# Load order, adapter layer and table loads ahead of a recurrence, and adapter products around the loop's end

**Profile.** How to read it: one execution, slowest core, us unless ns; L and a number is a source line. 1 busy time by engine, 2 the same in 40 slices (tenths; PEclk the granted TensorE clock), 3 DMA queues, 4 the chain that set the end, 5 groups by cost and what they waited for, 6 DMA issues and landing times.

```text
span 1009.4 us, 112576 instructions
## 1 busy us (share of the span) xinstructions
PE 958.2 (95%) x50964; PEld 794.0 (79%) x50964; DVE 824.3 (82%) x2500; ACT 619.9 (61%) x2798; POOL 185.6 (18%) x390
## 2 busy tenths in 40 slices
PE   5699999999999999999999998699999999999987
PEld 4699999999999999999999994255666666556655
DVE  2377787777877778877787774999999999999993
ACT  2578777777777877877777773334444544344430
POOL 0011111111111111111111111223322222222220
PEclk7899999999999999999999999889999999999999
DMA  6122331300101001010010101001000000011001
GB/s 214 48 85 73 106 102 43 117 26 23 36 26 34 26 23 36 26 34 26 23 36 23 36 26 36 6 1 40 31 23 23 23 23 23 23 33 37 23 23 42
DMA packets 38295, 42.02 MB, mean 42 GB/s; under 512 B 5120, under 2 KB 31232, under 8 KB 37120
## 3 DMA queue, kind: packets, MB, share of 16 engines
q1 hardware_dynamic: 36832, 40.55, 12.8%
q10 hardware_dynamic: 1440, 1.18, 0.4%
HBM read 32.80 MB, written 8.91 MB: 41 GB/s over the span
## 4 chain that ended last, share of the span: by engine, by line
PE 54%; DVE 32%; issue 7%; ACT 4%; DMA 1%; DVEq 1%; ACTq 1%; POOL 0%; POOLq 0%
PE bank L755 30%; PE bank L702 21%; DVE arena L618 10%; DVE wx L630 4%; DVE cx L634 4%; ACT cand_kept L368 2%; DVE cx L643 2%; DVE cx L647 2%; DVE wx L616 2%; DVE cx L639 2%; DVE none_h L555 2%; DVE y L658 2%; DMA bias<-in_bias 1%; PE bank L873 1%; PE bank L844 1%
## 5 line engine op out<-in xcount | busy, mean ns | idle before, releaser
L702 PE MATMUL bank<-x_ahead,wx 128*32 128x64 f32 x12376 | 344.0, 223 | 7.8 <-issue 4.6
L702 PEld LDWEIGHTS bank<-x_ahead,wx 128*32 128x32 f32 x12376 | 238.5, 110 | 8.2 <-issue 8.2
L755 PE MATMUL bank<-none_h,urz 128*32 128x32 f32 x16384 | 205.2, 199 | 4.1 <-issue 0.8
L755 PEld LDWEIGHTS bank<-none_h,urz 128*32 128x32 f32 x16384 | 182.6, 110 | 19.6 <-DVE none_h L555 13.1
L266 POOL TENSOR_TENSOR x<-x_f,h_gx 128x64 f32 x256 | 88.7, 346 | 534.1 <-PE bank L755 533.0
L873 PE MATMUL bank<-x,wl 128*128 (+1 forms) x384 | 179.4, 607 | 0.9 <-DVE rank_rows L597 0.9
L422 ACT ACTIVATE arena<-bank,bl 128x512 f32<-128x512 f32 x96 | 66.0, 687 | 159.6 <-PE bank L873 159.6
L755 PE MATMUL bank<-rh_f,uh 128*32 128x32 f32 x8192 | 150.8, 199 | 7.1 <-DVE rh_f L543 4.0
L873 PEld LDWEIGHTS bank<-x,wl 128*128 128x128 f32 x384 | 71.5, 192 | 81.1 <-issue 79.7
L755 PEld LDWEIGHTS bank<-rh_f,uh 128*32 128x32 f32 x8192 | 122.1, 111 | 9.1 <-DVE rh_f L543 7.0
L555 DVE TENSOR_TENSOR_SCAN none_h<-zero_z,cand_kept 128x64 f32<-128x64 f32 x512 | 121.5, 278 | 8.9 <-ACT cand_kept L368 7.4
(11 more groups left out here) (84 smaller groups left out, 1347.0 us busy)
## 6 DMA issues: line engine op xcount, KB each, us to landing
x_in<-in_x SPq DMA_DIRECT2D x34, 256.0 KB, 2.7
x_ahead<-in_x SPq DMA_DIRECT2D x130, 64.0 KB, 1.8
arena<-in_w SPq DMA_DIRECT2D x8, 1024.0 KB, 5.7
out<-y SPq DMA_DIRECT2D x32, 256.0 KB, 2.5
rank_rows<-in_bias_rows SPq DMA_DIRECT2D x1, 1024.0 KB, 4.8
arena<-scratch SPq DMA_DIRECT2D x64, 16.0 KB
cx<-in_cx SPq DMA_DIRECT2D x1, 768.0 KB, 4.4
wx<-in_wx SPq DMA_DIRECT2D x1, 768.0 KB, 6.7
```

The lines of the kernel that those rows point to most:

```text
L702: mm = pe.matmul(out[32 * j:32 * j + 32], weights(k, j, m), moving(k), start=False, stop=False, tile_position=(0, 32 * j), skip_group_chec ...
L755: mm = pe.matmul(out[32 * j:32 * j + 32], weights(k, j, m), moving(k), start=False, stop=k == 1, tile_position=(0, 32 * j), skip_group_che ...
```

**Old kernel.**

| what | value |
|---|---|
| median of three runs | 1011.36 us |
| the profiled execution's span | 1009.4 us |
| TensorE busy | 958.2 us (95%) |
| VectorE busy | 824.3 us (82%) |
| ScalarE busy | 619.9 us (61%) |
| GpSimd busy | 185.6 us (18%) |
| chain of waits that ended last | PE 54%, DVE 32%, issue 7%, ACT 4%, DMA 1% |
| loop over the steps begins, ends | 17.4 us, about 612.4 us |

**Computes.**

```python
# B, T, D, R = 32, 256, 256, 8; all float32
x = x + L0(cond, x)      # gated recurrence over T
x = x + L1(cond, x)      # leaky recurrence over T
x = x + L2(x, cond)      # gates, then scans over T
x = x + L3(x, cond)      # adapter

def L0_step(h, xz, xr, xh):
    z = sigmoid(xz + h @ U_z + vz); r = sigmoid(xr + h @ U_r + vr)
    return (1 - z) * h + z * tanh(xh + r * h @ U + vh)
def L1_step(h, z_t):
    return tanh(h * (1 - alpha) + sigmoid(h @ Wh.T + z_t @ Wz.T + b) * z_t)
def L2(x, h0):           # forget and input gates, normalized, then cumulative sums and products
    f = sigmoid(x @ W_f + b_f); i = sigmoid(x @ W_i + b_i); ...
def L3(x, ada_emb):
    c = layernorm(ada_emb) * gamma + beta
    h = gelu(c @ W1 + bias1)                     # "the adapter's first layer"
    a1, b1, a2, b2 = split(h @ W2 + bias2, 4)    # "the adapter products", one batch row each
    mid = gelu(x @ base_down + (x @ a2) @ b2)
    return x + (mid @ base_up + (mid @ b1) @ a1)
```

**Modification.** The loads are put in another order and in part on the other queue; the adapter's first layer, its Gelu and a table load for Gelu and for Sigmoid stand ahead of the recurrence; VectorE's start of the L1 state (`second_start`) stands inside the first step; behind the loop two adapter products stand one L1 step later, and the other two stand behind the first six gate products of L2. Cut to its core (comments name the tensors of a list; semaphore declarations are left out):

```diff
@@ loads: sync queue @@
-            for dst, name in WEIGHT_LOADS:                       # urz, uh
-                sp.dma_start(dst[:], io[name]).then_inc(weights_in, 16)
+            sp.dma_start(urz[:], io["urz"]).then_inc(weights_in, 16)
+            sp.dma_start(uh[:], io["uh"]).then_inc(second_in, 16)
             sp.dma_start(x_ahead[:, 1], io["x"][:, STEPS:2 * STEPS]).then_inc(ahead_loaded[1], 16)
+            for dst, name in SECOND_LOADS:                       # wh1, wz1
+                sp.dma_start(dst[:], io[name]).then_inc(second_in, 16)
             for s in range(2):
                 sp.dma_start(x_in[:, s], io["x"][:, s * SLOT:(s + 1) * SLOT]).then_inc(x_loaded[s], 16)
@@ loads: scalar queue (ADAPTER_LOADS now without cond_rows) @@
-            act.dma_start(bias_rows[:], io["bias_rows"]).then_inc(alpha_in, 16)
-            act.dma_start(leak[:], io["alpha"]).then_inc(alpha_in, 16)
+            act.dma_start(cond_rows[:], io["cond_rows"]).then_inc(stats_in, 16)
+            for dst, name in ROW_LOADS:                          # bias_rows, leak
+                act.dma_start(dst[:], io[name]).then_inc(rows_in, 16)
             for dst, name in ADAPTER_LOADS:                      # cond_slab, gamma, beta
                 act.dma_start(dst[:], io[name]).then_inc(adapter_in, 16)
-            for dst, name in SECOND_LOADS:
-                act.dma_start(dst[:], io[name]).then_inc(weights_in, 16)
             for dst, name in HIDDEN_LOADS:                       # w1, bias1
                 act.dma_start(dst[:], io[name]).then_inc(hidden_in, 16)
@@ scalar engine, ahead of the recurrence @@
+            act.wait_ge(ln_step, 3)
+            act.activation(std[:], var_eps[:], ACT.Sqrt).then_inc(std_done, 1)
+            act.activation(idle[:, 0:1], var_eps[:], ACT.Gelu).then_inc(table_done, 1)
+            act.wait_ge(hid_pre, 1)
+            act.wait_ge(hidden_in, 16 * len(HIDDEN_LOADS))
+            for m in range(HALVES):
+                act.activation(hid_f[:, m], pre_hid[:, m * B:(m + 1) * B], ACT.Gelu,
+                               bias=bias1[:, m:m + 1]).then_inc(hid_done, 1)
             act.wait_ge(bits_set, 1)
             act.wait_ge(seeds_ready, 8)
             seed_reset(0)
             seed_keep(0)
             seed_reset(1)
             seed_gate(1)
-            act.wait_ge(ln_step, 3)
-            act.activation(std[:], var_eps[:], ACT.Sqrt).then_inc(std_done, 1)
+            act.activation(idle[:, 1:2], var_eps[:], ACT.Sigmoid).then_inc(table_done, 1)
+            act.wait_ge(table_done, 2)
...
-            def hidden():
-                act.wait_ge(hid_copied, 1)
-                for m in range(HALVES):
-                    act.activation(hid_f[:, m], hid_raw[:, m], ACT.Gelu, bias=bias1[:, m:m + 1]).then_inc(hid_done, 1)
...
-                    if first and u == LAG:
-                        hidden()
@@ vector engine: bn_stats to var_eps now ahead of the wait for the adapter loads and of the seeds;
@@ the seeds from pre_const now behind the transpose into ada_f; then @@
-            dve.wait_ge(hidden_in, 16 * len(HIDDEN_LOADS))
-            dve.wait_ge(hid_pre, 1)
-            dve.tensor_copy(hid_raw[:].rearrange("p h b -> p (h b)"), pre_hid).then_inc(hid_copied, 1)
-            dve.wait_ge(hid_copied, 1)
-            dve.tensor_copy(h1_gx[:, 1, :, :, 0], cond_f[:]).then_inc(h1_done, 1)
+            def second_start():
+                dve.wait_ge(second_in, 16 * len(SECOND_LOADS) + 16)
+                dve.tensor_copy(h1_gx[:, 1, :, :, 0], cond_f[:]).then_inc(h1_done, 1)
...
                     reset_state(n, u)
+                    if first and u == 0:
+                        second_start()
@@ vector engine, behind the loop @@
-            for u in range(LAG):
+            second_gated(TURNS, 0)
+            second_sum(TURNS, 0)
+            for u in range(1, LAG):
                 second_gated(TURNS, u)
                 second_sum(TURNS, u)
-                adapter_rows(u)
-            adapter_rows(3)
+                adapter_rows(u - 1)
...
             forget_unit(0, 0, first=True)
             forget_unit(1, 1)
+            adapter_rows(2)
+            adapter_rows(3)
             scan_unit(0, 0, 0)
@@ tensor engine, ahead of the recurrence @@
             mm.then_inc(const_pre, 1)
+            pe.wait_ge(hidden_in, 16 * len(HIDDEN_LOADS))
+            pe.wait_ge(ada_done, 1)
+            mm = recur(lambda m: pre_hid[:, m * B:(m + 1) * B], lambda k, j, m: w1[:, k, m, j * BLK:(j + 1) * BLK],
+                       lambda k: ada_f[:, k])
+            mm.then_inc(hid_pre, 1)
             pe.wait_ge(ahead_loaded[0], 16)
             pe.wait_ge(wx_in, 16)
             pe.wait_ge(seeded, 3)
...
-            pe.wait_ge(hidden_in, 16 * len(HIDDEN_LOADS))
-            pe.wait_ge(ada_done, 1)
-            for m in range(HALVES):
-                for k in range(HALVES):
-                    mm = pe.matmul(pre_hid[:, m * B:(m + 1) * B], w1[:, k, m], ada_f[:, k],
-                                   start=False, stop=k == 1, skip_group_check=True)
-            mm.then_inc(hid_pre, 1)
-            pe.wait_ge(weights_in, 16 * len(WEIGHT_LOADS + SECOND_LOADS))
+            pe.wait_ge(weights_in, 16)
@@ tensor engine, second_gate @@
-                pe.wait_ge(h1_done, 1)
                 if sums:
                     pe.wait_ge(pre1_done, sums)
+                    pe.sem_inc(sums_seen, 1)
+                pe.wait_ge(h1_done, 1)
@@ tensor engine, behind the loop @@
             pe.wait_ge(hid_done, 2)
+            second_gate(1, T - LAG + 1)
             adapter_rows(0)
-            second_gate(1, T - LAG + 1)
+            second_gate(2, T - LAG + 2)
             adapter_rows(1)
-            second_gate(2, T - LAG + 2)
-            adapter_rows(2)
             pe.wait_ge(pre1_done, T)
             pe.wait_ge(h1_done, 1)
             pe.sem_inc(gate_pre, 1)
-            adapter_rows(3)
...
-            pe.wait_ge(rows_done, 4)
             for unit in range(2):
                 for mat in range(3):
                     gate_product(0, 0, unit, mat, first=True)
+            adapter_rows(2)
+            adapter_rows(3)
             for unit in range(2):
                 for mat in range(3):
                     gate_product(1, 1, unit, mat)
```

More of the change, by code:

```diff
@@ L96, in build_program @@
         ada_f = sb("ada_f", [P, HALVES, B])
-        hid_raw = sb("hid_raw", [P, HALVES, B])
         hid_f = sb("hid_f", [P, HALVES, B])
@@ L130, in build_program @@
         w2_in = [sem(f"w2_in{n}") for n in range(4)]
-        scanned, bits_set, seeds_ready, bias_done, hid_copied = (
-            sem("scanned"), sem("bits_set"), sem("seeds_ready"), sem("bias_done"), sem("hid_copied"))
+        scanned, bits_set, seeds_ready, bias_done = (
+            sem("scanned"), sem("bits_set"), sem("seeds_ready"), sem("bias_done"))
         seeded = sem("seeded")
@@ L136, in build_program @@
         const_pre = sem("const_pre")
-        alpha_in, hidden_in = sem("alpha_in"), sem("hidden_in")
+        rows_in, hidden_in, second_in = sem("rows_in"), sem("hidden_in"), sem("second_in")
+        table_done, stats_in = sem("table_done"), sem("stats_in")
         leak_zero, leak_done = sem("leak_zero"), sem("leak_done")
@@ L152, in build_program @@
         rank_loaded = [sem("rank_loaded0"), sem("rank_loaded1")]
-        pad_done = sem("pad_done")
+        pad_done, sums_seen = sem("pad_done"), sem("sums_seen")
         l2_pre, f_done, i_done, c_done = sem("l2_pre"), sem("f_done"), sem("i_done"), sem("c_done")
@@ L167, in build_program @@
         FIRST_LOADS = [(cond_f, "cond_f"), (cx, "cx")]
-        WEIGHT_LOADS = [(urz, "urz"), (uh, "uh")]
         SECOND_LOADS = [(wh1, "wh1"), (wz1, "wz1")]
-        ADAPTER_LOADS = [(cond_rows, "cond_rows"), (cond_slab, "cond_slab"), (gamma, "gamma"), (beta, "beta")]
+        ROW_LOADS = [(bias_rows, "bias_rows"), (leak, "alpha")]
+        ADAPTER_LOADS = [(cond_slab, "cond_slab"), (gamma, "gamma"), (beta, "beta")]
         HIDDEN_LOADS = [(w1, "w1"), (bias1, "bias1")]
@@ L488, in _ @@
             dve.memset(zero_leak[:], 0.0).then_inc(leak_zero, 1)
-            dve.wait_ge(alpha_in, 32)
+            dve.wait_ge(rows_in, 16 * len(ROW_LOADS))
             dve.memset(eps[:], EPS).then_inc(eps_done, 1)
@@ L494, in _ @@
                           bias_rows[:].rearrange("p a e -> p (a e)")).then_inc(bias_done, 1)
+            dve.wait_ge(stats_in, 16)
+            dve.bn_stats(stats[:], cond_rows[:]).then_inc(ln_step, 1)
+            dve.wait_ge(ln_step, 1)
+            dve.bn_aggr(mean_var[:], stats[:]).then_inc(ln_step, 1)
+            dve.wait_ge(ln_step, 2)
+            dve.tensor_scalar(var_eps[:], mean_var[:, 1:2], LN_EPS, None, ALU.add).then_inc(ln_step, 1)
             dve.wait_ge(bias_done, 1)
@@ L501, in _ @@
                 dve.tensor_copy(seed_g[:, m], *repeated(seed_g[:, m], bias_f[:, 3, m:m + 1])).then_inc(seeds_ready, 1)
+            dve.wait_ge(std_done, 1)
```

(11 more changed lines are left out.)

**Estimate beforehand.** The prediction saw the change act ahead of the loop, in the fourth step and behind the loop: 0.7 + 3.1 + 0.3 = 4.1 us off 1011.4 us, giving 1007.3 us, range 1004.3 to 1010.0 us.

**Outcome.** Change in run time: -0.26%.

The changed kernel takes 1010.11 us (median of ten runs, 1008.08 to 1011.93) against 1012.83 us of the kernel before (ten runs, 1010.21 to 1014.89). The ratio is 0.9974, with a 95% interval of 0.9963 to 0.9986: 2.7 us faster, with 1.4 to 3.7 us as the interval, where 4.1 us had been forecast. The time lies just outside the forecast range of 1004.3 to 1010.0 us.

What follows compares the result with a forecast made beforehand.

Steps and rivals of the forecast that it cites:

- The first gate, and 0.7 us left of it: Ahead of the loop: first reset gate near 17.3 us, about 2 us earlier; L1's start takes 1.3 us, 0.7 us remains.
- The fourth step's 3.1 us: Fourth step: two table loads and Gelu are all on the chain; reset gate possible at 39.1, not 42.25 us.
- a risk: First steps: TensorE's 2 to 3 us stalls beside bulk loads grow, with a late adapter load, giving about 1013 us.
- The end: 0.3 us left of 3.7 us: Behind the loop: gate products start 3.7 us earlier, but GpSimd's late clearing leaves VectorE only about 0.3 us.

**Why the prediction was wrong.**

The main cause of the measured 2.7 us is none of the moves. The change cuts the adapter's first layer into narrower products, which puts 48 more instructions ahead of TensorE's loop, and so a place at which TensorE stops for a block of code moves from 18 instructions behind the loop's first pass to 30 ahead of its end. With 48 instructions that compute nothing added to the kernel before, and nothing else, it took 1007.25 us in place of 1012.49 us, 5.2 us less (3.8 to 7.5 us by the interval). With the narrow products alone turned back in the changed kernel it took 1014.86 us against 1012.78 us before. The moves on their own therefore cost about 2 to 3 us (2.1 us at the old count, and 2.9 us at the new one, from 1007.25 to 1010.11 us), where 4.1 us had been forecast as their gain; the shift pays for them and leaves 2.7 us. The prediction had no term for it. That the forecast lies within 1.4 us of the measured gain is luck: two errors of over 5 us, of opposite sign, nearly cancel.

- **The first gate, and 0.7 us left of it.** It was said that the first reset gate would come about 2 us earlier and the L1 start inside the first step would take 1.3 us of that. The gate came at 18.90 us, 0.5 us earlier. The last adapter load released the layer at 13.84 us (forecast near 13.3 us), and the two-step products took 2.58 us at a granted clock of 0.50 where the forecast took their 1.44 us from rows at 0.99. TensorE's idle stretch had moved from behind those products to ahead of them. The L1 start took 0.25 us of the lead and not 1.3 us: from the first to the second reset gate it took 3.18 us in place of 2.93 us. But the forecast let the lead last, and it did not: TensorE stops for code between the second and the third reset gate of every trace, and the change reached that stop 0.5 us earlier (22.08 against 22.56 us) and left it 0.5 us later (26.07 against 25.60 us). At half clock it was 1.4 us behind at the gate of step 2.
- **The fourth step's 3.1 us.** It was said that two table loads and a Gelu lie on the chain there and that all of it goes. This step failed, by 2.6 us. They did lie on it, but from the gate of step 3 to that of step 4 it took 6.87 us in place of 7.36 us, 0.5 us less, and the gate of step 4 came 0.95 us later than before. In their place stands the wait for the block of code that had moved into the loop's first pass (a stop of 1.25 us at 40.64 us), at half clock. With the wide products back, so that no block is due there, the same stretch took 5.04 us: 2.3 us of the saving show. At the moved count, hoisting the tables was worth 1.0 us there (7.29 us in the kernel before with 48 instructions added, 6.32 us in the changed kernel with its adapter products put back). On the totals all that the change does ahead of the loop's end shows little: 1007.25 us against 1005.77 us in those two kernels, by four runs each, whose intervals overlap.
- **TensorE's stop behind the loop.** The trace before showed 3.08 us of "issue" in the middle of a product, and the prediction left it where it was; it named such stops only as a risk. It was the largest piece that went, and with it the half clock of the products behind it (granted clock 0.50 from 616 to 618 us before, 1.00 after). The kernel before with 48 instructions added shows the size: it is 5.3 us ahead at the first product with the normalized input, and 4.1 us of that arise between the loop's end and that product.
- **The loop's pace.** Taken as fixed, it went from 36.10 us to 36.00 us a turn. All three kernels with 424 instructions ahead of the loop run at 36.10 to 36.12 us, all four with 472 at 35.95 to 36.00 us. The difference stands in the step across the loop's jump back: median 2.29 to 2.30 us against 2.24 to 2.25 us in the traces.
- **The end: 0.3 us left of 3.7 us.** It was said that GpSimd's clearing, behind the last adapter product, would hold VectorE until near 643.2 us, so that moving the adapter products still gained 0.3 us. The wait was foreseen rightly, its size was not: this move costs 2.4 to 2.5 us. VectorE waited 2.56 us for GpSimd and its product came at 641.30 us. The gate products had been forecast at 622.9 us and came at 618.95 us, mostly since the 3.08 us stop was gone. From the gate products to VectorE's product it took 22.35 us where the forecast had 20.3 us. The term that was too small is GpSimd's work behind the clearing: its four small copies took 2.47 us in place of 0.65 us, beside VectorE's scans. Moving the adapter products alone, in the kernel before, made it slower, 1014.80 us, ratio 1.0016 (1.0006 to 1.0025); moving the clearing behind GpSimd's first products gave 1004.68 us, 5.4 us under the change.

Call what the change does up to the loop (loads, adapter layer, tables, L1 start) its first half, and the moved adapter products its second. In steps from one measured kernel to the next, the shift takes 5.2 us off 1012.5 us, the first half another 1.5 us (1007.25 to 1005.77 us, not clear of noise), and the second half puts 4.3 us back (1005.77 to 1010.11 us). That these end at 1010.1 us proves nothing, as each begins where the last one ended. More is shown by the stretch from the loop's end to VectorE's product: 33.4 us before, 29.3 us with the 48 instructions added, 29.2 us with the first half as well, and 31.7 us with the whole change. So the shift gives 4.1 us there, the first half nothing, and the second half costs 2.4 us; by itself at the old count it costs 2.5 us. The rest of its 4.3 us arises ahead of the loop's end in the traces, where the instructions are the same, and is not shown to be its doing.

What stays open: why an earlier start did not end the first stop of the loop earlier, whose end lay between 25.5 and 26.9 us in all seven traces; why the jump back costs 0.04 us less with the boundary inside the loop, when the instruction queue moves nothing during the loop; how other counts than 424 and 472 would come out, of which none was run; and how much of the differences of 1 to 2 us at the loop's end is chance. The granted clock falls in other places of the first 50 us in every trace, also between kernels with the same code there, and the kernel before alone spread over 1010.1 to 1015.1 us.

**What to carry to other kernels.**

An "issue" stop of microseconds in the middle of a run of equal instructions, at counts that repeat at a fixed distance and with a packet on the instruction queue beside it, was a fetch of code here. Where a trace shows such stops, count instructions from the program's start, and look which of these places falls into a loop's first pass or just behind its end, before a change of the code ahead of it is credited or blamed. When two variants are compared, pad them to the same count; here the layout alone was worth 5.2 us. And before moving a product behind a later one, follow every engine that waits for its semaphore: here a clearing of buffer space on GpSimd, off the chain before, took back more than the move gave (5.4 us came back when it was moved).

**What the runs showed of the hardware.**

- In the first pass of a 1536-instruction loop TensorE stopped at each of the code's block boundaries, 256 instructions apart, for 0.8 to 4.3 us on the chain, in all seven traces behind the same counts; all further passes had no such stop. After each stop the next block's transfer began 1.1 to 2.2 us later and took about 1 us, and TensorE went on 1.3 to 1.5 us behind its end: some 3.5 us a block at least, where the later passes use up 256 instructions in 1.5 us (a step of 2.25 us has 384).
- A boundary 18 instructions behind the loop cost 2.9 to 3.6 us at the loop's end in the three kernels that had it there; inside the loop's last 30 instructions it cost TensorE a pause of 1.3 to 2.4 us once, in the first pass, in part hidden, and none at the end.
- In the changed kernel GpSimd's four small copies into `rin_g` took 2.47 us beside VectorE's scans in place of 0.65 us, and the two scans 1.84 us in place of 1.26 us. The Trainium skill, page "GPSIMD Engine Reference", section "1. Specifications", says that GpSimd shares its SBUF interfaces with VectorE and contends with instructions that read two SBUF inputs; these numbers agree, and no run here separates the cause.
